# Turning the last attention tile with TensorE transposes into PSUM in a two-layer attention kernel

**Profiler page.** The page is one execution under the profiler, slowest core; times in us unless marked ns, Lnnn a source line. Parts: engine busy times, 40 slices in busy tenths (PEclk is TensorE's granted clock), DMA queues, the critical chain, the costliest instruction groups (busy, mean ns, idle before and its releaser), DMA issues.

```text
span 419.9 us, 7323 instructions; the slowest of 8 cores (413.8 to 419.9 us)
## 1 busy us (share of the span) xinstructions
PE 396.5 (94%) x2638; PEld 355.6 (85%) x2638; DVE 330.7 (79%) x527; ACT 270.2 (64%) x454; POOL 248.4 (59%) x145
## 2 busy tenths in 40 slices
PE   6697799999999999999999999999999997999995
PEld 4356779988997999899889979999999986888984
DVE  1299799988979899699889969999882366577983
ACT  2375896788578868767777877697665334335641
POOL 0365899696679678776958877698555001011421
PEclk9699899999999999999999999999999996999999
DMA  7939758857864885487568545856752000034443
GB/s 180 282 83 282 193 131 259 214 116 177 222 189 102 246 218 139 121 253 192 130 194 224 147 112 146 225 117 145 213 130 68 2 0 0 2 82 99 104 106 112
DMA packets 52531, 62.55 MB, mean 149 GB/s; under 512 B 5584, under 2 KB 45648, under 8 KB 52048
## 3 DMA queue, kind: packets, MB, share of 16 engines
q1 hardware_dynamic: 51952, 61.04, 56.3%
q10 hardware_dynamic: 544, 1.05, 0.8%
HBM read 19.60 MB, written 1.05 MB: 49 GB/s over the span
## 4 chain that ended last, share of the span: by engine, by line
PE 82%; DVE 7%; DMA 5%; ACT 2%; issue 2%; SPq 2%; POOL 1%; ACTq 0%; DVEq 0%
PE a_ps L349 45%; PE s_ps L349 18%; PE m_ps L349 17%; DMA x_raw<-x_dram 2%; DMA pt<-turned 2%; DVE turned L826 2%; SPq L297 1%; DVE neg_max L1002 1%; DVE pt_lo L836 1%; PE s_ps L479 1%; ACT pexp L755 1%; DVE pexp L813 1%; POOL in_lo L1058 1%; ACT kt L645 1%; DVE kt L989 0%
## 5 line engine op out<-in xcount | busy, mean ns | idle before, releaser
L1058 POOL TENSOR_TENSOR pt_lo<-pt,pt_hi 128x1024 fp32r<-128x1024 f32 (+2 forms) x51 | 115.6, 2267 | 94.8 <-ACT pt_hi L645 94.4
L826 DVE STREAM_TRANSPOSE turned<-pexp 128x1024 f32<-128x1024 f32 x72 | 149.2, 2073 | 3.7 <-ACT pexp L755 3.7
L349 PE MATMUL a_ps<-v,pt_hi 128*128 128x256 f32 x752 | 137.5, 283 | 3.3 <-POOL pt_lo L1058 2.6
L349 PEld LDWEIGHTS a_ps<-v,pt_hi 128*128 128x128 f32 x752 | 118.2, 190 | 7.5 <-POOL pt_lo L1058 3.5
L349 PE MATMUL a_ps<-v,pt_lo 128*128 128x256 f32 x376 | 106.2, 282 | 0.0
L684 ACT ACTIVATE pexp<-pexp,neg_max 128x1024 f32<-128x1024 f32 x64 | 73.5, 1149 | 37.7 <-DVE neg_max L818 37.6
L813 DVE CUSTOM_DVE_ANT_0 pexp<-s_ps,fixed 128x1024 f32<-128x1024 f32 x64 | 78.0, 1218 | 18.1 <-PE s_ps L349 18.0
L349 PE MATMUL s_ps<-kt,qs 128*128 128x512 f32 x256 | 77.2, 425 | 2.9 <-ACT kt L645 2.5
L645 ACT ACTIVATE pt_hi<-pt 128x1024 fp32r<-128x1024 f32 (+4 forms) x59 | 54.4, 935 | 28.3 <-DMA pt<-turned 25.9
L349 PEld LDWEIGHTS a_ps<-v,pt_lo 128*128 128x128 f32 x376 | 71.7, 191 | 0.0
L349 PE MATMUL a_ps<-v,in_hi 128*128 128x256 f32 x336 | 62.7, 287 | 2.8 <-POOL in_lo L1058 2.8
(11 more groups left out here) (125 smaller groups left out, 466.7 us busy)
## 6 DMA issues: line engine op xcount, KB each, us to landing
pt<-turned SPq DMA_DIRECT2D x288, 128.0 KB, 2.7
tok<-x_tok_dram SPq DMA_DIRECT2D x15, 512.0 KB, 6.4
x_raw<-x_dram SPq DMA_DIRECT2D x14, 512.0 KB, 4.7
kt<-kt SPq DMA_DIRECT2D x7, 512.0 KB, 4.9
x_raw<-x_dram ACTq DMA_DIRECT2D x2, 512.0 KB, 7.7
tok<-qkv_w_dram SPq DMA_DIRECT2D x1, 768.0 KB, 5.0
out_dram<-u SPq DMA_DIRECT2D x3, 256.0 KB, 2.9
fixed<-consts_dram SPq DMA_DIRECT2D x1, 576.0 KB, 13.5
```

The costliest lines, as they stand in the source:

```text
L349: return nc.tensor.matmul(o, a, b, start=start, stop=stop)
L826: nc.vector.transpose(turned_32[:, slot, :, :, :].rearrange("p q a c -> p a q c"), pexp[:, n % 2, :].rearrange("p (a r q) -> p a q r", a=N ...
L1058: nc.gpsimd.tensor_tensor(by_quadrants(pt_lo, layer, n, part), by_chunks(layer, n, part), by_quadrants(pt_hi, layer, n, part).bitcast(F32) ...
```

**Starting point.**

| what | value |
|---|---|
| time before, median of 3 runs | 423.62 us (422.19 to 424.69) |
| the profiled execution's own time | 421.67 us |
| span of its slowest core (core 0); of all cores | 419.9 us; 413.8 to 419.9 us |
| mean granted TensorE clock, core 0 | 0.980 |
| busy, core 0: PE, VectorE, ScalarE, GpSimd | 396.5, 330.7, 270.2, 248.4 us |
| chain that ended last: share of PE, VectorE, DMA, ScalarE | 82%, 7%, 5%, 2% |
| block turns on VectorE (`turned`), count and mean | 72, 2073 ns |
| moves (`pt<-turned`), count, size, median from issue to landing | 288, 128.0 KB, 2.7 us |
| stores of two tiles, count, size, median from issue to landing | 3, 256.0 KB, 2.9 us |

**Computes.**

```
def _L1_conv_ref(x, gn_w, gn_b, qkv_w, qkv_b, proj_w, proj_b):
    h = _group_norm(x, gn_w, gn_b).reshape(B, C, H * W)
    qkv = jnp.einsum('oc,bcn->bon', qkv_w, h) + qkv_b[None, :, None]
    q, k, v = jnp.split(qkv, 3, axis=1)
    scale = C ** (-0.5)
    attn = jax.nn.softmax(jnp.einsum('bcn,bcm->bnm', q, k) * scale, axis=-1)
    h = jnp.einsum('bcm,bnm->bcn', v, attn)
    h = jnp.einsum('oc,bcn->bon', proj_w, h) + proj_b[None, :, None]
    return x + h.reshape(B, C, H, W)
```

**Modification.** Tile 7 of layer 1, the last one, no longer goes through the block turn, the four moves, and the remainder shared between VectorE and GpSimd. TensorE turns its eight 128x128 chunks with transposes into `s_ps[0]`, whose last scores (of tile 6) have been read by then; they stand in its list after turn 4 and before attend 6. ScalarE rounds each half (four chunks, 128x512) from PSUM to `pt_hi`, after it has scaled tile 5's values; VectorE takes each half's remainder from PSUM too, before it adds tile 4. attend 7 waits once for each half. SyncE's list ends with the moves of tile 6 before the stores. GpSimd does nothing for tile 7.

```diff
@@ -208,6 +208,7 @@
             sems(s) for s in ("scores", "shifts", "exps", "blocks_turned", "pt_hi_done",
                               "pt_lo_pool", "inv_sums", "values"))
         pt_lo_dve = sem("pt_lo_dve")
+        last_turned, last_hi, last_lo = (sem(s) for s in ("last_turned", "last_hi", "last_lo"))
         pt_moved = [[sem(f"pt_moved{block}_{slot}") for slot in range(SLOTS[block])]
                     for block in range(2)]
         scaled = sem("scaled")
@@ -247,6 +248,10 @@
         pt_lo = (pt_lo_own[:, 0, :, :], pt_lo_own[:, 1, :, :],
                  in_lo[:, 0, :].rearrange("p (a c) -> p a c", c=P))
 
+        def turned_half(h):
+
+            return s_ps[0][:, h, :].rearrange("p (a c) -> p a c", c=P)
+
         def slot_of(layer, n):
 
             return n % SLOTS[layer]
@@ -335,7 +340,7 @@
                 part = slice(first_tile * P, (last_tile + 1) * P)
                 sp.dma_start(out_v[:, :, part], u[:, :, part]).then_inc(stored, 16)
 
-            for t in range(NT):
+            for t in range(NT - 1):
                 move_quadrants(1, t)
             for t in range(0, NT - 2, 2):
                 store(t, t + 1)
@@ -385,9 +390,10 @@
             def attend(layer, n):
                 t = n % NT
                 slot = n // NT % 2 if layer == 0 else OWN % 2
+                by_pe = layer == 1 and n == NT - 1
                 if layer == 0:
                     pe.wait_ge(pt_lo_pool[0], n + 1)
-                else:
+                elif not by_pe:
                     pe.wait_ge(pt_lo_dve, n + 1)
                 if layer == 0 and n >= 2:
                     pe.wait_ge(z_lo_done, n - 1)
@@ -400,7 +406,9 @@
                 elif layer == 1:
                     pe.wait_ge(added, n - 3)
                 for m in range(NT):
-                    if layer == 1 and m == pool_from(n):
+                    if by_pe and m % (NT // 2) == 0:
+                        pe.wait_ge(last_lo, m // (NT // 2) + 1)
+                    elif layer == 1 and not by_pe and m == pool_from(n):
                         pe.wait_ge(pt_lo_pool[1], n + 1)
                     if t == 0 and m % 2 == 0:
                         if layer == 0:
@@ -616,6 +624,15 @@
                     last = nc.tensor.transpose(value_bank(1, t)[:, rows(k)], ut[:, t % 2, rows(k)], ident)
                 last.then_inc(turned, 1)
 
+            def turn_last():
+
+                pe.wait_ge(exps[1], NT)
+                for a in range(NT):
+                    last = nc.tensor.transpose(s_ps[0][:, a // (NT // 2), rows(a % (NT // 2))],
+                                               pexp[:, 1, rows(a)], ident)
+                    if a % (NT // 2) == NT // 2 - 1:
+                        last.then_inc(last_turned, 1)
+
             group_averages(0)
             group_averages(1)
             fold_biases()
@@ -635,6 +652,8 @@
                     attend(1, t - 3)
                 if t >= 4:
                     turn(t - 4)
+                if t == NT:
+                    turn_last()
 
         @block.scalar
         def _(act):
@@ -756,6 +775,14 @@
                                      s_ps[t % 2][:, :, :].rearrange("p h n -> p (h n)"), ACT.Exp,
                                      bias=neg_max[:, t:t + 1],
                                      accum_out=row_sum[:, t:t + 1]).then_inc(exps[1], 1)
+
+            def take_last_hi():
+
+                act.wait_ge(values[1], NT - 2)
+                for h in range(2):
+                    act.wait_ge(last_turned, h + 1)
+                    copy(pt_hi[1][:, h * NT // 2:(h + 1) * NT // 2, :], turned_half(h))\
+                        .then_inc(last_hi, 1)
 
             def scale_values(t):
                 if t >= 2:
@@ -789,8 +816,10 @@
             for t in range(3, NT + 4):
                 if t >= 4:
                     scale_values(t - 4)
-                if t - 2 < NT:
+                if t - 2 < NT - 1:
                     take_hi(1, t - 2)
+                if t - 2 == NT - 1:
+                    take_last_hi()
                 if t < NT:
                     exponentials_1(t)
 
@@ -818,17 +847,23 @@
                 nc.vector.tensor_scalar(neg_max[:, t:t + 1], row_max[:, t:t + 1], -1.0, None, ALU.mult)\
                     .then_inc(shifts[0], 1)
 
+            def invert_sum(layer, n):
+                t = n % NT
+                nc.vector.reciprocal(inv_sum[:, t:t + 1], row_sum[:, t:t + 1])\
+                    .then_inc(inv_sums[layer], 1)
+
             def turn_blocks(layer, n):
                 dve.wait_ge(exps[layer], n + 1)
+                if layer == 1 and n == NT - 1:
+                    invert_sum(layer, n)
+                    return
                 slot = slot_of(layer, n)
                 if n >= SLOTS[layer]:
                     dve.wait_ge(pt_moved[layer][slot], moves_before(layer, n))
                 nc.vector.transpose(turned_32[:, slot, :, :, :].rearrange("p q a c -> p a q c"),
                                     pexp[:, n % 2, :].rearrange("p (a r q) -> p a q r", a=NT, q=QUADS))\
                     .then_inc(blocks_turned[layer], 1)
-                t = n % NT
-                nc.vector.reciprocal(inv_sum[:, t:t + 1], row_sum[:, t:t + 1])\
-                    .then_inc(inv_sums[layer], 1)
+                invert_sum(layer, n)
 
             def take_lo(n):
                 dve.wait_ge(pt_hi_done[1], 2 * n + 1)
@@ -1011,6 +1046,13 @@
                         u[:, k, rows(t)], ALU.add, ALU.add)
                 last.then_inc(added, 1)
 
+            def take_last_lo():
+                for h in range(2):
+                    dve.wait_ge(last_hi, h + 1)
+                    chunks = slice(h * NT // 2, (h + 1) * NT // 2)
+                    less_hi(pt_lo[1][:, chunks, :], turned_half(h), pt_hi[1][:, chunks, :])\
+                        .then_inc(last_lo, 1)
+
             take_t_lo(0)
             take_v_lo(0)
             take_v_lo(1)
@@ -1028,8 +1070,10 @@
                     turn_blocks(1, t - 1)
                 if t < NT:
                     max_scores(t)
-                if t - 2 < NT:
+                if t - 2 < NT - 1:
                     take_lo(t - 2)
+                if t - 2 == NT - 1:
+                    take_last_lo()
                 if t >= 5:
                     add_tile(t - 5)
 
```

**After the run.** Change in run time: -0.48%.

The changed kernel took 422.95 us (median of 20 runs, 420.58 to 463.61) beside 424.32 us for the kernel before in the same rounds (420.65 to 438.99). In some executions of either kernel the cores of one die show a lower granted clock and take some per cent longer (the highest values of both), and the ratio leaves these out: 0.9952, 95% interval 0.993 to 0.9974. So it is faster by 2.0 us (0.0048 x 424), between 1.1 and 3.0 us. The point lies just inside half a per cent, the interval on both sides of it.

The account below looks back on a forecast made before the run. The end was taken as bound by tile 7's block turn and moves, for which attend 7 waits. Closing that gap saves 1.8 us less 0 to 0.2, so 423.62 less about 1.7 gives 421.9 us, range 420.4 to 423.3.

Parts of the forecast that it names:

- The transposes would cost TensorE nothing: Behind turn 4, eight transposes need 0.9 to 1.1 us, inside TensorE's 0.94 us wait; attend 6 moves 0-0.2 us.
- The halves on ScalarE and VectorE would be ready in time: Halves end on ScalarE by 409.4, VectorE's second half's remainder by 410.4, ahead of turn 5 at 410.86; attend 7 doesn't wait.
- VectorE's 2 us and the four moves would be worth nothing in themselves: The 2.00 us off VectorE and the moves save nothing, as tile 6's own moves still release attend 6.
- The size of the gap: TensorE's wait before attend 7: start moves from 412.80 to 411.0, saving 1.8 us, less 0 to 0.2 us.
- The way to end slower: First store delays tile 6's moves 2.89 us, transposes don't overlap (1.2 beyond the gap): 425.9 us; chance of slower 0.04.

**Why the prediction was right: a wait closed by work put into another wait.**

The measured ratio says 2.0 us less (1.1 to 3.0); the forecast was 1.7 us less, 421.9 us, within 0.5% as the likeliest, and the time measured was 422.95 us, inside the range of 420.4 to 423.3.

**The main cause.** TensorE no longer waits before the last tile's matmuls. Over the eight cores of one profiled execution each, the gap between the last two tiles' matmuls was 1.49 us on the mean (0.87 to 1.97) and is now zero (they overlap by 0.02 us); the stretch over both tiles fell from 7.94 to 6.22 us and the tail behind the last scores from 19.55 to 17.85. Three runs show that it is this wait and not the work taken away. With the old block turn and moves of the last tile put back as work that nothing reads, the gain stayed (ratio 0.9959, both tiles in 6.22 us). With the transposes placed one step later, so that the last tile waited again, the gain was gone (ratio 1.0013, both tiles in 8.45 us on seven of eight cores), though no block turn and no move was there. And with the last tile's block turn done twice in the kernel before, 2.05 us more on the chain that its matmuls wait for, these started 2.07 us later (ratio 1.0053).

**The transposes would cost TensorE nothing: right.** They were put at 0.9 to 1.1 us, in a wait of 0.94 us for the tile before. They took 1.04 us. On the slowest core 0.86 us of idle time were left behind them, on four of the eight cores none, and still that tile's matmuls began 0.05 to 0.06 us after its remainder was ready on every core. The step from the last scores to that tile's start did not move (7.61 before, 7.57 after). The Trainium skill, "TensorE: Matmul & The Clock Gate", section on the PE-mode transpose, gives about 275 ns for a 128x128 transpose of bf16 in a kernel; here each fp32 one shows 272 ns in the trace. Eight of them overlap into 1.04 us.

**The halves on ScalarE and VectorE would be ready in time: right, with slack.** By bounds of 0.93 and 0.96 us for a half the last remainder was put about 0.5 us ahead of its use; measured were two halves in 1.07 us on ScalarE and in 1.28 us on VectorE, ready 1.45 us ahead on the slowest core and at least 1.30 on all.

**VectorE's 2 us and the four moves would be worth nothing in themselves: right.** The tile before still waits for its own moves (2.97 us for the last), then 0.85 us on ScalarE and 0.97 us on VectorE. VectorE was idle just ahead of that remainder even with the old block turn back in its list (1.08 us on the slowest core, 0.35 to 2.00 over all eight). Why the old chain was long can be read in the trace: a block turn of 2.0 us, four issues of 0.6 us, a move of 2.9 us, one after another. The Trainium skill, "VectorE: DVE Perf Modes", section on the three transpose paths, says that VectorE turns 32x32 blocks only, while TensorE turns a full 128x128 into PSUM; this kernel agrees, as its block turn needs four moves of 128 KB to place the quadrants and the transposes need none.

**The size of the gap: right for the slowest core, too large as a mean, and one term missing.** The 1.8 us were read from core 0, where the gap was 1.78 us; the eight cores had 1.49 us on the mean. (The prediction puts the new start at 411.1 in one place and at 411.0 in the sum; the measured start, 0.13 us after that of the turn before it, fits 411.0.) What the sum left out is the clock. On core 7 of the kernel before, the granted clock was 1.00 through 1.75 us of idle time and 0.64 on the mean of the 4.70 us after it (full speed is 2.4 GHz, the lower level 1.2 GHz, so a part of them ran at the lower level), and the last tile's matmuls took 4.62 us instead of 3.13. That makes 0.19 us of the 1.70 us over eight cores. In the profiled execution of the changed kernel no core lost its clock there. With the block turn done twice, which lengthened both waits, six of eight cores lost it on one of the last two tiles. So a closed wait can pay more than its length, on a core that is hit by 1.5 us. In a single profile of eight cores this is one case of eight; how often it hits the slowest core in timed runs is not known, and that the change prevents it there is not shown. That the forecast of 1.7 us meets the 1.70 us of the tail is in part luck: a gap that was too large as a mean and a term that was missing nearly cancel.

**The way to end slower did not occur.** It was that the first store, now issued behind the moves of the tile before, would hold these up by 2.9 us, and that the transposes would not overlap and cost 1.2 us more. The store was issued right behind the last of those moves (406.43 us, the move at 405.80 on the slowest core), and yet the time from the end of that tile's block turn to ScalarE's first copy of its values was 5.62 us on the mean of eight cores, 5.51 before. The transposes did overlap. The forecast of 425.9 us also counted twice: with the moves 2.9 us late the wait would have been 3.8 us long, and 2.2 us of transposes would have fitted into it.

**What stays open.** The tail's 1.70 us and the timed 2.0 us agree within the interval; whether the 0.3 us between them are chance or clock falls in other runs can't be told. A run that put eight idle matmuls into the lengthened wait (ratio 1.005 with them, 1.0053 without) did not separate waiting from the clock: on seven of eight cores the clock had fallen one wait earlier.

**What to carry to other kernels.**

At the end of a software pipeline, look for a long chain through engines and moves that the last item runs alone, and for a wait ahead of it that has nothing to do with it: work for the last item that fitted into that wait cost nothing here, even on the cores where it filled the whole wait, and the same work one place later gave the whole gain back here. Price such a change by the one wait that it closes (1.5 us on the mean), not by the work that it takes away (2.0 us of VectorE and four moves), and read that wait on all cores, not only the slowest.

**What the runs showed of the hardware.**

TensorE's clock fell behind short waits between two tiles' matmuls, on some cores and not on others. In the kernel before it fell on one core of eight, behind 1.75 us of idle time; with the transposes one step later on one of eight, behind 1.85 us; with the block turn done twice on six of eight, behind 2.11 to 2.65 us; and with eight matmuls added to that kernel on seven of eight, behind 2.11 to 2.68 us and ahead of the added matmuls. A tile's 24 matmuls then took 4.24 to 4.64 us instead of 3.13, at a mean granted clock of 0.64 or 0.65 in the stretches that were read. But other cores kept full speed behind waits of 1.91, 2.41 and 2.57 us, so the length of the wait does not decide it alone, and what else does stays open. The Trainium skill, "TensorE: Matmul & The Clock Gate", section on why this matters for your kernels, advises against idle gaps between bursts of matmuls, but only against gaps longer than any of these waits. Here the clock fell behind shorter ones, and the measurement decides.

VectorE took 0.68 us for a 128x512 remainder with one operand in PSUM (two in 1.28, as the second starts before the first has ended). With both operands in SBUF it took 0.55 us for 128x384 when it started ahead of GpSimd's share (up to 1.95 us when that had started first), and 0.96 us for 128x768; a straight line through 0.55 and 0.96 gives 0.69 us for 128x512, an estimate. So reading PSUM cost it nothing that shows.
